# Spreading the quantization of W_proj over the second tile's gate steps, in groups of three

### Which function is being tuned?

```python
x = L0_attn_x                                   # 16 x 2048 x 1024
# gated linear recurrence on the normalized input
n = layernorm(x)
r, i = sigmoid(n @ W_r.T), sigmoid(n @ W_i.T)
log_a = 8 * r * log_sigmoid(lambd)
b = sqrt(max(1 - exp(2 * log_a), 0)) * (i * n)
x = x + scan(h_t = exp(log_a)_t * h_(t-1) + b_t)
# feed-forward with ternary weights
q(W) = sign(W/g) * min(round(|W/g|), 1),  g = mean(|W|) + 1e-6
h = gelu(layernorm(x) @ q(W_fc).T)              # 4096 wide
x = x + layernorm(h, ln_w, ln_b) @ q(W_proj).T
```

### Which lines change?

In the second tile, the weights' steps after the first take three pieces instead of four (two on ScalarE, one on VectorE) and stand at the end of a gate step, after its last operation, instead of after its first exponential. The halves of the first outputs and the evacuations stand where they do in the later tiles: one half per step from step 1 on, evacuations after steps 3, 5 and 7. The last four pieces (28 to 31) are scaled on ScalarE after the gates' tail, and clamped after the evacuation of output 3. The tiny matmuls of outputs 4 to 7 come after the first half of output 5.

```diff
-    def gate_step(k, e, prep2, pe_fill=None, mid=None, copy_on="scalar"):
+    def gate_step(k, e, prep2, pe_fill=None, mid=None, copy_on="scalar", last=None):
...
         gates_l3(k, e)
         gates_qm(k, e)
+        if last:
+            last()
...
-        for i in range(4 * n, 4 * n + 3):
+        todo = range(4) if n == 0 else range(1 + 3 * n, 4 + 3 * n)
+        for i in todo[:-1]:
             wp_quant_a("scalar", i)
-        wp_quant_a("vector", 4 * n + 3)
-        for i in (4 * n + 3, 4 * n, 4 * n + 1, 4 * n + 2):
+        wp_quant_a("vector", todo[-1])
+        for i in (todo[-1], *todo[:-1]):
             wp_quant_b(i)
...
         def mid_0():
             out3["toks"] = sums_out(st3_tok[(0, NH - 1)], pS, rs3_t, [fc_a["R0"]])
-            weights_step(1)
 
         def fill_1():
             out3["mm"] = sums_mm(out3["toks"], rs3_t, pS, pQ, s_free)
+            half(0, 0)
 
         def mid_1():
             rows3(out3["mm"])
-            weights_step(2)
 
         table_for(AF.Exp)
-        gate_step(1, 0, prep2, fill_0, mid_0, None)
-        gate_step(1, 1, prep2, fill_1, mid_1, None)
+        gate_step(1, 0, prep2, fill_0, mid_0, None, lambda: weights_step(1))
+        gate_step(1, 1, prep2, fill_1, mid_1, None, lambda: weights_step(2))
         for e in range(2, ND):
             def fill():
-                half(0, e - 2)
+                half(0, e - 1)
                 if e in CW_AT:
                     out3["cw"] = cw_mm(*range(*CW_AT[e]))
 
-            if e in (4, 6):
-                evac(0, (e - 4) // 2)
-            gate_step(1, e, prep2, fill, lambda: weights_step(e + 1) if e < 7 else None, None)
+            gate_step(1, e, prep2, fill, None, None, lambda: weights_step(e + 1))
             if e in CW_AT:
                 cw_out(out3["cw"], *CW_AT[e])
-        half(0, 6)
+            if e in (3, 5, 7):
+                evac(0, (e - 3) // 2)
         half(0, 7)
-        evac(0, 2)
-        cw_out(cw_mm(4, 5, 6, 7), 4, 8)
         return prep2
...
         gate_tail(k, prep2, None if k < 2 else "scalar")
         y_part(k - 1, 4, 0, 9)
+        if k == 1:
+            for i in range(28, NH):
+                wp_quant_a("scalar", i)
         evac(k - 1, 3)
+        if k == 1:
+            for i in range(28, NH):
+                wp_quant_b(i)
         y_part(k - 1, 4, 9, 26)
         st2 = sums_out(stat_pair(prep2, 6, pS, s_free, direct(k)), pS, rs_t, applied)
...
         y_part(k - 1, 5, 0, 16)
+        if k == 1:
+            cw_out(cw_mm(4, 5, 6, 7), 4, 8)
         evac(k - 1, 4)
```

### What does the profiler show before the change?

One profiled execution on the slowest core, in us unless ns is written; L12 is line 12 of the kernel. 1 busy time (PEld: TensorE's weight loads), 2 busy tenths in 40 slices (PEclk: granted clock), 3 DMA queues, 4 the chain that ended last, 5 costly groups with the idle time before them and its releaser, 6 DMA issues.

```text
span 1350.4 us, 18567 instructions; the slowest of 8 cores (1344.9 to 1350.4 us)
## 1 busy us (share of the span) xinstructions
PE 1246.4 (92%) x6260; PEld 526.2 (39%) x6260; DVE 841.3 (62%) x1508; ACT 755.1 (56%) x1165; POOL 23.2 (2%) x44
## 2 busy tenths in 40 slices
PE   2755677999999999999999999999999999999998
PEld 0212233444444444444444434444444434444443
DVE  3688667866557836676557836675557835675333
ACT  3688797854557363863467273864467264851310
POOL 2000001200000000000000000000000000000000
PEclk8877899989999999999999999999999999999999
DMA  9953865622000210012000210022000200000001
GB/s 209 288 189 108 245 208 172 195 63 71 1 1 25 63 39 1 8 47 71 0 1 24 69 34 1 9 58 60 1 1 24 78 25 1 9 32 24 1 24 39
DMA packets 32782, 85.13 MB, mean 63 GB/s; under 512 B 4016, under 2 KB 4016, under 8 KB 32688
## 3 DMA queue, kind: packets, MB, share of 16 engines
q1 hardware_dynamic: 26928, 67.16, 16.8%
q0 software_dynamic: 5760, 16.78, 5.0%
HBM read 71.34 MB, written 16.78 MB: 65 GB/s over the span
## 4 chain that ended last, share of the span: by engine, by line
PE 77%; ACT 10%; issue 5%; DVE 4%; DMA 3%; SPq 0%; ACTq 0%; DVEq 0%; POOL 0%; POOLq 0%
PE yp L589 30%; PE gp L466 28%; PE gp L345 13%; PE pS L493 2%; DMA wp_f<-wp 1%; ACT gp L357 1%; ACT qi L661 1%; PE pS L269 1%; ACT gp L363 1%; ACT stx L661 1%; ACT wp_f L638 1%; ACT stq L219 1%; ACT t_a L367 1%; PE pS L242 1%; DMA lam_pp<-lam 1%
## 5 line engine op out<-in xcount | busy, mean ns | idle before, releaser
L466 PE MATMUL gp<-ln,wfc_f 128*128 128x512 bf16 x2048 | 460.7, 382 | 3.0 <-DVE wfc_f L667 3.0
L589 PE MATMUL yp<-g_f,wp_f 128*128 128x512 bf16 x2048 | 454.9, 380 | 0.5 <-DVE tmp L605 0.5
L476 ACT ACTIVATE g_f<-gp 128x512 bf16<-128x512 f32 x256 | 152.3, 597 | 343.3 <-PE gp L466 337.5
L466 PEld LDWEIGHTS gp<-ln,wfc_f 128*128 128x128 fp8e4 x2048 | 194.9, 98 | 264.9 <-issue 44.2
L589 PEld LDWEIGHTS yp<-g_f,wp_f 128*128 128x128 fp8e4 x2048 | 198.2, 98 | 252.7 <-issue 18.4
L482 DVE TENSOR_TENSOR gsq_f<-g_f 128x512 bf16<-128x512 bf16 x256 | 108.7, 425 | 236.7 <-ACT g_f L476 219.5
L345 PE MATMUL gp<-ln,wr_q 128*128 128x512 bf16 x512 | 126.3, 390 | 18.7 <-ACT t_a L367 6.6
L345 PE MATMUL gp<-ln,wi_q 128*128 128x512 bf16 x512 | 122.8, 383 | 5.3 <-DVE t_q L388 4.4
L510 DVE TENSOR_SCALAR g_f<-g_f,lnw_pp 128x512 bf16<-128x512 bf16 x256 | 87.0, 348 | 18.5 <-PE pS L493 18.5
L357 ACT ACTIVATE gp<-gp 128x1024 f32<-128x1024 f32 x64 | 64.5, 1008 | 52.6 <-PE gp L345 52.4
L219 ACT ACTIVATE stq<-xb 128x512 bf16<-128x512 f32 x128 | 79.0, 618 | 7.1 <-DVE xb L411 4.9
(11 more groups left out here) (157 smaller groups left out, 1066.0 us busy)
## 6 DMA issues: line engine op xcount, KB each, us to landing
wp_f<-wp SPq DMA_DIRECT2D x32, 512.0 KB, 6.3
y<-xb SPq DMA_DIRECT2D x64, 256.0 KB, 3.0
xb<-x SPq DMA_DIRECT2D x48, 256.0 KB, 4.1
ln<-wp POOLq DMA_DIRECT2D x10, 512.0 KB, 4.9
wp_f<-wp POOLq DMA_DIRECT2D x9, 512.0 KB, 5.9
xb<-x SPq DMA_DIRECT2D x8, 512.0 KB, 7.3
wfc_f<-wfc SPq DMA_DIRECT2D x8, 512.0 KB, 19.5
g_f<-wfc SPq DMA_DIRECT2D x8, 512.0 KB, 18.7
```

Of the source, the lines that this page charges most:

```text
L466: fn = lambda E, d=d: E.matmul(bank(h % 4), wfc_q[:, h * D + d * 128:h * D + (d + 1) * 128], ch(ln[k % 2], d), start=(d == 0), stop=(d == ...
L476: gelu_tok[(k, h)] = p.op("scalar", lambda E: E.activation(ch(g_sb, h), bank(h % 4), AF.Gelu))
L589: fn = lambda E, kh=kh: E.matmul(pY[b][:, :], wp_q[:, (d * NH + kh) * 128:(d * NH + kh + 1) * 128], ch(g_sb, kh), start=(kh == 0), stop=(k ...
```

### What were the times without the change?

| | |
|---|---|
| time, median of 3 | 1350.52 us (1350.01 to 1352.36) |
| the profiled execution | 1351.9 us, span of its slowest core 1350.4 us |
| TensorE (PE) busy | 1246.4 us, 92% |
| VectorE (DVE), ScalarE (ACT) busy | 841.3 us (62%), 755.1 us (56%) |
| 207.70 to 249.60 us: PE, DVE, ACT busy, granted PE clock | 32.55, 32.36, 37.84 us, 0.96 |
| 249.60 to 291.80 us: the same | 38.88, 31.59, 29.91 us, 0.90 |
| 291.80 to 322.70 us: the same | 30.88, 24.46, 5.68 us, 0.97 |
| PE waits 207 to 322 us | 6.0 us for ScalarE's a (t_a), 3.3 us for squares (stq), 2.0 us for t_q |

### What did the forecast say?

ScalarE and VectorE were to set the pace in the second tile's gates; 11.8 us won, less 2.6, 4.0 and 3.4, left 1.8 us, about cancelled by a lowered TensorE clock: 1350.3 us, range 1345.5 to 1354.

### Did it help?

With the change the kernel took 1356.12 us (median of 5, 1355.04 to 1356.71) against 1350.01 us before (median of 5, 1349.28 to 1352.36).

The account below looks back on a forecast made before the run.

Parts of the forecast that it names:

- the gates: Second tile's gate steps four to seven: 7.5, 9.5, 7.5 and 9.5 us, 34 against 43.2 us; eighth step 11.8 us earlier.
- my sum: Eighth step begins near 272.8, output 4 starts some 9.8 us after that step's exponential.
- the last line of the sum: From the eighth step's gain to what is left: 11.8 - 2.6 - 4.0 - 3.4 = 1.8 us.
- a later output 4: Third evacuation follows the eighth step's three VectorE pieces; output 4 starts 9.8 us after its exponential, against 7.2: 2.6 us.
- the wait for the sums: ScalarE meets the last four pieces before the second norm's sums; matmuls 13 us after output 4's, against 9.1: 4.0 us.
- the tiny matmuls: On TensorE, now behind the second norm's sums' matmuls: 3.4 us of the gain given back.
- a lowered clock: TensorE's clock after the idle time and the tiny matmuls: charged about as much as the 1.8 us left.
- The turn of the buffer: Piece 31 goes into piece 28's buffer: reading 28 to the use of 31 taken as 5.1 us.
- The rival: Experiments' theory B: output 5's tiny matmuls, with what queues behind them on VectorE, are the loss; no chance given.
- The case for slower: Piece 31's reload queues behind stores and the lowered clock holds through outputs 5 and 6: about 1354 us; slower 0.26.

### Why was the prediction wrong?

I had forecast 1350.3 us, no change, with 1354 us as the upper end. It took 1356.12 us (ratio 1.0034, 1.0023 to 1.0044).

**The main cause.** Piece 31 of W_proj is reloaded into the buffer of piece 28. After the change pieces 28 to 31 are scaled in one row on ScalarE, ahead of the copy that the second norm's sums wait for. So the reload begins only when piece 28 has been read, ScalarE waits 5.08 us in front of piece 31, and TensorE, which has finished output 4, waits 5.38 us for the sums. With nothing changed but piece 28 scaled earlier, at the end of the eighth gate step, the kernel took 1348.79 us, 6.9 us less by the ratios (0.9983 against 1.0034) and faster than the kernel before. With piece 31 merely put behind the norm's rows in the queues, its reload asked for as late as ever, it took 1348.85 us (0.9987). So it is the place in an in-order queue that costs, not the late data.

The kernel before had the same turn of that buffer (3.57 us of VectorE's idle time at 278.03) inside the gate steps. TensorE had 10.5 us of outputs and 3.4 us of tiny matmuls to do there, and waited 1.97 us in all, as its timeline of before shows:

```profile
273.65 10.52 PE L589 MATMUL yp<-g_f,wp_f 128*128 128x512 bf16 x48
...
289.36 1.07 PE L242 MATMUL pS<-xb,ones_f 128*32 128x512 f32 x2 [1.97 <-ACT stq L219]
```

The change moved the turn to where TensorE had only the rest of output 4.

**Right: the gates.** I put the steps at 7.5, 9.5, 7.5 and 9.5 us and the eighth step 11.8 us earlier; the trace has 7.5, 9.5, 7.5, 9.9 and 12.25 us. The longer steps are those behind an evacuation on VectorE, as reckoned. I put output 4 at 9.8 us behind that step's exponential; it was 282.49 - 272.34 = 10.15 us. Output 4 started at 282.49, where my sum had 282.6.

**Wrong: what is given back.** The step that failed is the last line of the sum: of 11.8 us won in the gates, 2.6 us go to a later output 4, 4.0 us to the wait for the sums and 3.4 us to the tiny matmuls, and the 1.8 us left go to a lowered clock. The turn of the buffer was in the sum, but it and the clock were priced too low, and one wait was left out.

- The sums' matmuls were to start 13 us after output 4's first, a loss of 4.0 us against before. They started 297.62 - 282.49 = 15.1 us after it, a loss of 6.1 us. The turn of the buffer, taken from the trace of before as 5.1 us, measured 7.2 us. From issue to landing the reload took 6.5 us; before, 4.5 us. Of these 2.0 us, 1.6 us lie ahead of its first packet, which moved 2.9 us after the issue instead of 1.25 us, and for the last 1.1 us of that all 16 DMA engines of the core were idle. So shared bandwidth can explain only the smaller part. A 256 KB store and a 256 KB load were issued 0.1 and 0.5 us behind the reload, where before they came 1.1 and 1.5 us behind, and two of VectorE's clamps ran in the same time (289.15 to 290.52 us). No run separates these: what held the reload's start is open. The Trainium skill, DMA: Bandwidth & Descriptors, section "Issuing engines are not separate DMA queues", says that transfers of all issuing engines run on the same 16 DMA engines and interleave; the trace agrees, with 0.27 MB of the reload and 0.10 MB of the load moved in the same stretch, 293.0 to 294.2 us.
- The lowered clock was charged at 1.8 us, a figure with no row behind it. The sums' matmuls took 2.01 us and the first half of output 5 took 5.03 us, against 1.06 and 3.47 us when the wait was filled with wide matmuls: 2.5 us. The granted clock was 0.63 in that stretch, a mix of 1.2 and 2.4 GHz, after a wait of 5.4 us. The Trainium skill, TensorE: Matmul & The Clock Gate, section "What's actually happening", says that the gate has just two levels and goes by how busy the engine has recently been; the filled wait agrees, with 1.00 in the same stretch.
- Output 7's wait of 1.02 us was not in the sum. VectorE's queue holds the copy of the tiny matmuls' sums ahead of the evacuation of output 4 and five normalizations, so it idled 6.94 us and then evacuated output 5 too late.

Together 2.1 + 0.7 + 1.0 = 3.8 us, which is the 3.7 us by which the feed-forward started later than in the kernel before. The other 0.9 us of the 4.6 us by the ratio, or 2.4 us of the 6.1 us between the medians, is not explained here; each trace is one execution, and 3.7 us lies inside the ratio's interval of 3.1 to 5.9 us.

**The rival.** The other explanation was that the tiny matmuls, which now come behind output 5's first half, are the loss. That is true in part. They were free in the kernel before, where TensorE waited anyway, and cost 3.4 us now, as reckoned. With 96 of the 128 put into the wait the kernel took 1352.38 us, 2.8 us less by the ratios and still slower than before (1.0013, 1.0003 to 1.0024). Taking the wait away gives more than twice that, 6.3 to 6.9 us.

**The case for slower.** I had named a reload queued behind stores and a clock that stays low through outputs 5 and 6, at 1354 us. That came true only in part. The reload was late, but it was issued 0.1 us ahead of the store; the clock was low through the sums and most of output 5's first half, and back at 1.00 from 303.0 us. The time of 1356.12 us lies above this case too.

### What carries over to other kernels?

When more pieces than buffers are handled in one row, the last of them holds a whole reload, and everything behind it in that engine's queue waits as well (here 5.1 us on ScalarE, and 5.4 us on TensorE behind it). Count the buffers against the pieces, and put the piece that must wait behind the work that others wait for, or free its buffer one stage earlier. When work moves out of a stage with idle time on the slowest engine, price it twice: what the engine no longer waits there, and what it had done for free in that wait.

### What did the runs show of the hardware?

Wide matmuls that filled a wait kept TensorE's clock up; tiny ones, with part of the wait left, did not. Behind the 5.4 us wait the granted clock was 0.63 over 7.0 us (0.60 to 0.72 on the eight cores). With 22 matmuls of 512 columns in the wait it was 1.00 in the same stretch, on all eight. With 96 matmuls of 4 columns there, and 1.1 to 2.5 us of the wait left, it was 0.59 to 0.72, and 16 wide matmuls took 5.5 us on the slowest core instead of 3.5 us.

What the clock does behind a run of tiny matmuls is not settled. The 128 matmuls of 4 columns, issued without a pause in 3.2 to 3.6 us, came behind a full-speed stretch in three kernels. Where the wait was taken away, by scaling piece 28 earlier or by putting piece 31 behind the norm's rows, the 10.3 us behind them ran at 0.83 to 0.89 on all eight cores of both kernels. Where the wait was filled with wide matmuls, they ran at 1.00 on seven cores and at 0.71 on the slowest. In the changed kernel, where a slow stretch came first, it was 1.00 on six cores and 0.83 on two. One core's trace would have shown a rule here that the other seven do not bear out.
